# Dense opening in another order: stores, stacks, small items, row maxima and statistics of the first attention layer

## The chip, the cores and the metric

The kernel runs on one core of a Trainium2 chip. The metric is device time in microseconds (us) of one execution. Three timed executions of the kernel before took 1028.35, 1027.26 and 1023.7 us, median 1027.26 us; a fourth, the profiled one, took 1022.73 us, with a span of 1021.0 us between its first and last instruction. All profile rows below are from that fourth execution.

## The reference: two attention layers, each followed by a mixture of experts

The input x is 8 batches of 256 tokens of 256 features; the context has the same shape. Cut to what matters, the reference is:

```python
x = x + L0_xattn(layernorm(x), ctx, ctx, mask, Wq, bq, Wk, bk, Wv, bv, Wo, bo)   # 16 heads of 16, dense, masked
x = x + L0_ffn(layernorm(x))       # 4 experts, the best one per token, gelu
x = x + L1_xattn(layernorm(x), ctx, ctx, Wq, Wk, Wv, Wo)                         # 16 heads, block-sparse
x = x + L1_ffn(layernorm(x))       # 8 experts, the two best, relu, layernorm at the end

def L0_xattn(q, k, v, mask, ...):
    score = einsum(qh, kh); score = where(mask, -1e9, score)
    out = einsum(softmax(score), vh)
    return out @ Wo.T + bo
```

## The kernel before: one opening, then a loop over batches

The program is five phases with a barrier after each: setup, attention of layer 0 (dense), mixture of layer 0, attention of layer 1 (sparse), mixture of layer 1. One function, attention, serves both layers; the flag sparse tells them apart. Nothing is scheduled by a planner: each engine runs its own instruction list in the order in which the code is written, and waits on semaphores. A DMA is issued by SP or ScalarE (ACT) from that list too, so what stands behind a waiting DMA waits with it.

In attention a loop step i handles batch i's probabilities. The scores of a batch are computed twice. scores_q (L1027) makes each head's scores with queries on partitions, and VectorE (DVE) takes their row maxima (maximum, L797, into the tile m). TensorE (PE) turns the maxima (max_turn), DVE splits them in two bf16 rows (max_parts, L803, tile mp), and a DMA lays these rows into the query stack qs (max_rows, L379). scores_k (L1050) then makes the transposed scores with the maximum subtracted inside the matrix product; ACT takes exp; GpSimd (POOL) multiplies by the mask's counts; PE makes outputs; DVE normalises. Step i also computes batch i+1's maxima and prepares batch i+2 (norm_tokens, turn_x, turn_c, queries, keys, splits into three bf16 parts). The parts go to DRAM (store_part, L402, for batch 0; store_parts, L358, for the others) and come back re-laid as stacks (stack_first, L407, for batch 0; stack, L367). For batch 0 the key stack comes back as six DMAs of 128 KB (semaphore k_first) and the query stack as two times six DMAs of 64 KB (stack_lo for heads 0 to 7, stack_hi for heads 8 to 15).

Before the loop stands the opening. It makes batch 0's row maxima (PE's loop of scores_q at L1184), and beside it fifteen small "items" of the mask: PE makes each in one of two PSUM banks (turn_floor L1131, sum_floor L1140, spread_keep L1149) and ACT copies it out (allow L641, unseen_in L645, kept_in L650). An item may start only when the item two places before it has been copied out (function item, L1116). From the unseen items a row per batch goes to DRAM (L442, L448) and comes back into the key stacks (fall_in, L659, issued by ACT). The statistics of x for batches 2 and 3 (take(2), deviations(2)) and for batches 4 to 7 (take(3), deviations(3)) need one square root each on ACT (root, L616). The output bias bo is split in three bf16 rows on DVE (L926 to L936) and stored by SP (L446) into the tile bo3, which project_out uses from step 1 on.

## Time and profile before

| quantity | value |
| --- | --- |
| profiled execution, its span | 1022.73 us, 1021.0 us |
| timed executions | 1023.7 to 1028.35 us, median 1027.26 us |
| PE busy | 831.7 us (81%) |
| DVE busy | 645.3 us (63%) |
| ACT busy | 457.2 us (45%) |
| POOL busy | 424.6 us (42%) |
| mean granted clock of PE | 0.896 of full speed |
| PE busy in tenths, slices 1 to 13 of 25.5 us | 5 4 4 8 9 9 9 9 9 9 9 9 8 |
| DMA moved | 95.10 MB, mean 93 GB/s |

The slices are fortieths of the span. The first three, up to 77 us, are setup and the opening of the dense attention: PE is busy about half of the time there, and 80 to 90% from the fourth slice on, where the loop runs.

### The profile page before, as it was taken

The page shows a single profiled execution, that of the slowest core. Times are in us where ns is not written, and L with a number is a line of the kernel's source. Part 1 is how long each engine was busy: PE and PEld are TensorE (multiplying, and loading weights), DVE is VectorE, ACT ScalarE, POOL GpSimd, SP SyncE. Part 2 cuts the span into 40 slices and gives each one's busy share as a digit, 9 for nine tenths or more (in the row PEclk, how much of TensorE's full clock was granted, in tenths as well). Part 3 has the DMA queues.
Part 4 walks back from the last instruction along what each step waited for, and adds up shares of the span by engine and source line. Part 5 has one row for each costly group of instructions (what it writes and reads, how often), then busy time and mean ns, then how long its engine had stood idle before and what let it go on. Part 6 is the DMA issues. An engine that isn't in the chain of part 4 may idle for free. (4 is left out here: it accounts for less than half of the span.)

```text
span 1021.0 us, 19967 instructions
## 1 busy us (share of the span) xinstructions
PE 831.7 (81%) x6406; PEld 628.1 (62%) x6407; DVE 645.3 (63%) x1350; ACT 457.2 (45%) x763; POOL 424.6 (42%) x412
## 2 busy tenths in 40 slices
PE   5448999999984869999955899999885639999954
PEld 4326656566542859999832566666553639999941
DVE  5456688887733632222258799999976756656657
ACT  4254434444341344444241666666562225555522
POOL 2104676656783022222121355556453015555522
PEclk9678999999997579999975999999997559999987
DMA  6604445445412201111066555554311202222235
GB/s 170 136 23 124 106 105 143 110 126 116 120 43 69 97 27 42 32 41 32 22 119 170 134 137 131 139 142 137 100 45 53 83 22 68 70 70 72 70 113 169
DMA packets 127715, 95.10 MB, mean 93 GB/s; under 512 B 15994, under 2 KB 120607, under 8 KB 127520
## 3 DMA queue, kind: packets, MB, share of 16 engines
q1 hardware_dynamic: 104976, 58.75, 23.3%
q10 hardware_dynamic: 17104, 20.25, 6.0%
q0 software_dynamic: 5568, 15.25, 5.0%
q8 instruction: 37, 0.61, 0.3%
q14 instruction: 30, 0.25, 0.1%
HBM read 66.88 MB, written 26.50 MB: 91 GB/s over the span
## 5 line engine op out<-in xcount | busy, mean ns | idle before, releaser
L719 ACT ACTIVATE a_pt<-ps 128x512 f32<-128x512 f32 x256 | 144.9, 598 | 162.5 <-PE ps L1059 146.0
L477 POOL TENSOR_TENSOR a_pt<-a_pt,a_counts 128x512 int32<-128x512 int32 x128 | 163.8, 1303 | 120.7 <-ACT a_pt L719 120.0
L801 DVE TENSOR_REDUCE a_m<-ps 128x2 f32<-128x512 f32 (+1 forms) x256 | 164.6, 680 | 53.7 <-PE ps L1039 35.7
L1036 PE MATMUL ps<-a_ks,a_qs 96*128 96x256 bf16 x512 | 115.1, 294 | 46.2 <-DVE a_m L801 21.8
L1839 PE MATMUL ps<-f_xsT,f_w 128*128 128x128 f32 x1232 | 150.8, 279 | 0.0
L1839 PEld LDWEIGHTS ps<-f_xsT,f_w 128*128 128x128 f32 x1232 | 146.2, 196 | 0.1
L1869 PE MATMUL ps<-w,f_hT 128*128 x616 | 142.8, 380 | 2.1 <-DVE f_y L1676 1.3
L1869 PEld LDWEIGHTS ps<-w,f_hT 128*128 128x128 f32 x616 | 112.6, 190 | 15.8 <-issue 2.9
L1649 DVE TENSOR_TENSOR f_hT<-ps,f_b 128x512 f32<-128x512 f32 (+1 forms) x58 | 50.2, 866 | 111.0 <-PE ps L1839 109.9
L830 DVE RECIPROCAL a_sums<-a_sums 128x128 f32<-128x128 f32 x128 | 112.8, 919 | 6.4 <-ACT a_out L606 6.4
L1059 PE MATMUL ps<-a_qs,a_ks 99*128 99x256 bf16 (+1 forms) x512 | 94.9, 277 | 18.3 <-ACT a_pt L719 11.0
L1036 PEld LDWEIGHTS ps<-a_ks,a_qs 96*128 96x128 bf16 x512 | 47.1, 101 | 94.5 <-DVE a_m L801 49.6
L1423 POOL DMA_INDIRECT f_xs<-normed,f_source x58 | 59.3, 1023 | 106.9 <-DVE f_source L1642 83.9
L1487 ACT COPY f_w<-w 128x1024 f32 (+1 forms) x58 | 76.6, 1325 | 26.7 <-issue 16.6
L1498 ACT ACTIVATE f_hT<-f_hT 128x512 f32<-128x512 f32 (+1 forms) x58 | 44.7, 770 | 88.8 <-DVE f_hT L1649 88.8
L1059 PEld LDWEIGHTS ps<-a_qs,a_ks 99*128 99x128 bf16 (+1 forms) x512 | 44.5, 99 | 52.6 <-ACT a_pt L719 22.8
L1086 PE MATMUL ps<-a_pt,a_vz 128*32 128x256 f32 x1024 | 70.9, 396 | 5.3 <-POOL a_pt L477 4.0
L1086 PE MATMUL ps<-a_pt,den_ones 128*32 128x256 f32 x1024 | 69.5, 390 | 0.0
L1039 PE MATMUL ps<-floor,identb 128*128 128x256 bf16 (+1 forms) x256 | 67.2, 291 | 0.0
L1438 POOL DMA_INDIRECT results<-f_y,f_target x39 | 40.1, 1027 | 57.4 <-DVE f_y L1676 57.4
L1438 POOL DMA_INDIRECT results<-y_carried,f_target x19 | 18.7, 986 | 104.3 <-DVE y_carried L1678 104.3
L485 POOL TENSOR_TENSOR a_sums<-a_sums,a_times 128x256 f32<-128x256 f32 x32 | 23.2, 726 | 91.9 <-DVE a_sums L830 91.7
(286 smaller groups left out, 1264.4 us busy)
## 6 DMA issues: line engine op xcount, KB each, us to landing
w<-in_L_ffn_W ACTq DMA_DIRECT2D x32, 512.0 KB, 4.1
parts<-a_parts SPq DMA_DIRECT2D x32, 384.0 KB, 3.0
a_qs<-parts SPq DMA_DIRECT2D x192, 64.0 KB, 2.8
a_ks<-parts SPq DMA_DIRECT2D x168, 64.0 KB, 2.9
normed<-f_xn SPq DMA_DIRECT2D x8, 512.0 KB, 3.3
w<-results SPq DMA_DIRECT2D x10, 256.0 KB, 6.5
ctx<-in_ctx SPq DMA_DIRECT2D x8, 256.0 KB, 3.3
ctx_carried<-in_ctx SPq DMA_DIRECT2D x8, 256.0 KB, 4.2
```

Of the source, the lines that this page charges most:

```text
L477: nc.gpsimd.tensor_tensor(bits, bits, counts[p][:, :], ALU.mult).then_inc(s["p"], 1)
L719: nc.scalar.activation(pt[:, n % PB, :], ps_st[:, n % 2, :], ACT.Exp).then_inc(s["p" if sparse else "exp"], 1)
L801: nc.vector.tensor_reduce(dst, src, AX.X, ALU.max).then_inc(s["max"], 1)
L830: nc.vector.reciprocal(quarter, quarter).then_inc(s["rec"], 1)
L1036: op = nc.tensor.matmul(ps_s[:, n % 2, t * S:(t + 1) * S], qs[p][0:SROWS, head(n), t * P:(t + 1) * P], ks[p][0:SROWS, head(n), :], start=T ...
L1039: op = nc.tensor.matmul(ps_s[:, n % 2, t * S:(t + 1) * S], c.identb[:, :], c.floor[:, bass.ds(QT * b + t, 1), :].rearrange("p o k -> p (o ...
L1059: op = nc.tensor.matmul(ps_st[:, n % 2, t * S:(t + 1) * S], ks[p][0:KROWS, head(n), t * P:(t + 1) * P], qs[p][0:KROWS, head(n), :], start= ...
L1086: op = nc.tensor.matmul(out, lhs, rhs, start=start, stop=stop, tile_position=(0, 32 * g), skip_group_check=not sparse)
L1423: nc.gpsimd.indirect_dma_start(out=xs[q][:, :], out_offset=None, in_=xn_dram[:, :], in_offset=bass.IndirectOffsetOnAxis(ap=source[:, j:j + ...
L1487: nc.scalar.copy(w1[p][:, :], c.w1[:, bass.ds(e * (KT * F), KT * F)]).then_inc(s["w1"], 1)
L1839: op = nc.tensor.matmul(ps_h[p][:, f * P:(f + 1) * P], w1[p][:, k * F + f * P:k * F + (f + 1) * P], xsT[p][:, k, :], start=k == 0, stop=k ...
L1869: op = nc.tensor.matmul(ps_y, hT[p][:, f, :], c.w2[:, bass.ds(e * (FT * D) + f * D, D)], start=f == 0, stop=f == FT - 1)
```

## The change: the same work in another order

No arithmetic changes. For the dense layer:

- SP issues both stores of batch 0's parts first, and then the key stack; it stores the first unseen row right after that. It lays out both halves of batch 1's stacks in the opening. The bo store moves from the opening to the end of step 0.
- ACT copies out the three kept items between the splits of batch 1, then makes the floor rows; the other nine items are interleaved one by one with heads 7 to 15 on PE.
- The rows of batch 0's maxima are issued by ACT (first_max_rows, semaphore m_first) instead of SP. This holds for the sparse layer too, where SP also lays out batch 1's second half in the opening.
- DVE takes statistics (2) behind batch 0's maxima, and statistics (3) and the bias split inside step 0. The root for (3) is inside step 0 on ACT. The last split of batch 1's keys (k_low(1)) stands behind head 1's maximum.

```diff
@@ -287,3 +287,3 @@
             bo_part = c.bo_part
-        names += " k_first"
+        names += " k_first m_first"
         first_tiles = (0, QT, 2 * QT, 4 * QT, NT)
@@ -426,6 +426,11 @@
             store_part(0, 1)
-            stack_first(1, slice(0, H), "k_first")
             if sparse:
+                stack_first(1, slice(0, H), "k_first")
                 fetch(2)
-            store_part(0, 0)
+                store_part(0, 0)
+            else:
+                store_part(0, 0)
+                stack_first(1, slice(0, H), "k_first")
+                sp.wait_ge(s["item"], 4)
+                sp.dma_start(c.unseen_dram[0:2].rearrange("(o b) k -> o (b k)", o=1), c.unseen[:, 0:2 * S]).then_inc(s["unseen_out"], 16)
             stack_first(0, slice(0, H // 2), "stack_lo")
@@ -439,9 +444,4 @@
             stack(1, 1, 0)
+            stack(1, 1, 1)
             if not sparse:
-                sp.wait_ge(s["item"], 4)
-                sp.dma_start(c.unseen_dram[0:2].rearrange("(o b) k -> o (b k)", o=1), c.unseen[:, 0:2 * S]).then_inc(s["unseen_out"], 16)
-            max_rows(0, 0)
-            if not sparse:
-                sp.wait_ge(s["bo_step"], 5)
-                sp.dma_start(c.bo3[:, :], bo_part).then_inc(s["bo_out"], 16)
                 sp.wait_ge(s["item"], 16)
@@ -451,3 +451,3 @@
                     load(i + 2, p)
-                if has_max:
+                if has_max and later(i):
                     stack(i + 1, 1 - p, 1)
@@ -458,2 +458,5 @@
                     max_rows(i + 1, 1 - p)
+                if not sparse and not later(i):
+                    sp.wait_ge(s["bo_step"], 5)
+                    sp.dma_start(c.bo3[:, :], bo_part).then_inc(s["bo_out"], 16)
 
@@ -658,2 +661,9 @@
 
+            def first_max_rows():
+
+                for a, split in enumerate(("m_step", "m_parts")):
+                    row = SROWS + a * NC
+                    act.wait_ge(s[split], 1)
+                    act.dma_start(qs[0][row:row + NC, :, :], mp[0:NC * H, a, :]).then_inc(s["m_first"], 16)
+
             def fall_in(b, p):
@@ -677,7 +687,11 @@
                 unseen_in(3, 0)
+                act.wait_ge(s["keep"], 2)
                 high(1, 0, qf, s["qf"], s["q_sent"], s["q_hi"])
+                kept_in(4, 1)
                 middle(1, 0, qf, s["q_rest"], s["q_mid"])
+                kept_in(5, 2)
                 k_high(1)
+                kept_in(6, 3)
                 middle(1, 1, kf, s["k_rest"], s["k_mid"])
-                root(2)
+                floor_rows(2 * QT, NT)
                 count_in(0, 0)
@@ -686,11 +700,8 @@
                 fall_in(1, 1)
-                act.wait_ge(s["keep"], 2)
-                for g in range(1, 4):
-                    kept_in(3 + g, g)
-                floor_rows(2 * QT, NT)
-                for b in range(2, B):
-                    allow(5 + b, b)
                 for g in range(1, 4):
-                    unseen_in(12 + g, g)
-                root(3)
+                    allow(4 + 3 * g, 2 * g)
+                    allow(5 + 3 * g, 2 * g + 1)
+                    unseen_in(6 + 3 * g, g)
+                first_max_rows()
+                root(2)
             if sparse:
@@ -711,2 +722,3 @@
                 root(2)
+                first_max_rows()
                 root(3)
@@ -725,2 +737,4 @@
                         c_out(i + 2, p)
+                    if n == 12 and not sparse and not later(i):
+                        root(3)
                     if n == 4:
@@ -731,4 +745,5 @@
                             act.wait_ge(s["unseen_out"], 32)
-                            act.wait_ge(s["bo_out"], 16)
                             act.wait_ge(s["item"], 16)
+                        if not sparse and later(i):
+                            act.wait_ge(s["bo_out"], 16)
                         load_weights(i)
@@ -805,3 +820,5 @@
                 if later(b):
-                    dve.wait_ge(s["m_rows"], 32 * b)
+                    dve.wait_ge(s["m_first"], 32)
+                if later(b, 2):
+                    dve.wait_ge(s["m_rows"], 32 * (b - 1))
                 n = NC * H
@@ -860,2 +877,16 @@
 
+            def split_bias():
+
+                dve.wait_ge(F["bo"], 16)
+                bo, left = c.bo_row, c.bo_rest
+                nc.vector.tensor_copy(bo_part[:, 0, :], bo).then_inc(s["bo_step"], 1)
+                dve.wait_ge(s["bo_step"], 1)
+                nc.vector.tensor_tensor(left, bo, bo_part[:, 0, :], ALU.subtract).then_inc(s["bo_step"], 1)
+                dve.wait_ge(s["bo_step"], 2)
+                nc.vector.tensor_copy(bo_part[:, 1, :], left).then_inc(s["bo_step"], 1)
+                dve.wait_ge(s["bo_step"], 3)
+                nc.vector.tensor_tensor(left, left, bo_part[:, 1, :], ALU.subtract).then_inc(s["bo_step"], 1)
+                dve.wait_ge(s["bo_step"], 4)
+                nc.vector.tensor_copy(bo_part[:, 2, :], left).then_inc(s["bo_step"], 1)
+
             def deviations(n):
@@ -913,6 +944,2 @@
                 k_rest(1)
-                k_low(1)
-                dve.wait_ge(F["x_rest"], 16)
-                take(2)
-                deviations(2)
             if sparse:
@@ -921,17 +948,12 @@
                 maximum(0, n)
+                if n == 1 and not sparse:
+                    k_low(1)
             max_parts(0)
-            take(3)
-            deviations(3)
-            if not sparse:
-                dve.wait_ge(F["bo"], 16)
-                bo, left = c.bo_row, c.bo_rest
-                nc.vector.tensor_copy(bo_part[:, 0, :], bo).then_inc(s["bo_step"], 1)
-                dve.wait_ge(s["bo_step"], 1)
-                nc.vector.tensor_tensor(left, bo, bo_part[:, 0, :], ALU.subtract).then_inc(s["bo_step"], 1)
-                dve.wait_ge(s["bo_step"], 2)
-                nc.vector.tensor_copy(bo_part[:, 1, :], left).then_inc(s["bo_step"], 1)
-                dve.wait_ge(s["bo_step"], 3)
-                nc.vector.tensor_tensor(left, left, bo_part[:, 1, :], ALU.subtract).then_inc(s["bo_step"], 1)
-                dve.wait_ge(s["bo_step"], 4)
-                nc.vector.tensor_copy(bo_part[:, 2, :], left).then_inc(s["bo_step"], 1)
+            if sparse:
+                take(3)
+                deviations(3)
+            else:
+                dve.wait_ge(F["x_rest"], 16)
+                take(2)
+                deviations(2)
             for i, p, has_max, has_prep in steps(dve):
@@ -952,2 +974,8 @@
                             invert(i - 1, n // 4 + 2, n % 4)
+                    elif n == 10 and not later(i):
+                        take(3)
+                    elif n == 13 and not later(i):
+                        deviations(3)
+                    elif n == 14 and not later(i):
+                        split_bias()
                     elif n == LAST_OUTPUTS + 1 and later(i):
@@ -1052,3 +1080,5 @@
                 if n == 0:
-                    pe.wait_ge(s["m_rows"], 32 * (b + 1))
+                    pe.wait_ge(s["m_first"], 32)
+                    if later(b):
+                        pe.wait_ge(s["m_rows"], 32 * b)
                     if not sparse:
@@ -1093,2 +1123,4 @@
                     pe.wait_ge(s["qf"], qf_count)
+                    if not sparse:
+                        pe.wait_ge(s["bo_out"], 16)
                     if later(b):
@@ -1182,2 +1214,4 @@
                 keys(1, 1)
+                for g in range(1, 4):
+                    spread_keep(3 + g, g)
                 pe.wait_ge(s["k_first"], SLOTS * 16)
@@ -1185,6 +1219,5 @@
                 scores_q(0, 0, n)
-                if not sparse and n in (4, 5, 6):
-                    spread_keep(n, n - 3)
-                if not sparse and n in (9, 11, 13, 15):
-                    turn_floor((n + 5) // 2, (n - 5) // 2)
+                if not sparse and n >= 7:
+                    g, third = divmod(n - 4, 3)
+                    sum_floor(n, g) if third == 2 else turn_floor(n, 2 * g + third)
             if not sparse:
@@ -1193,8 +1226,3 @@
             if not sparse:
-                turn_floor(11, 6)
-                turn_floor(12, 7)
-                for g in range(1, 4):
-                    sum_floor(12 + g, g)
                 pe.wait_ge(s["item"], 16)
-                pe.wait_ge(s["bo_out"], 16)
             pe.wait_ge(s["kmark"], (2 if sparse else 4) * 16)
```

SP in the dense opening, from batch 0's first store on; parts is the DRAM copy, a_ks and a_qs are the key and query stacks. Before:

```order
L404 DMA parts<-a_parts 128x6x256 [waits a0_k_parts]
L411 DMA a_ks<-parts 16x16x256 [waits a0_k_sent]
L411 DMA a_ks<-parts 16x16x256 x5
L404 DMA parts<-a_parts 128x6x256 [waits a0_q_parts]
L411 DMA a_qs<-parts 16x8x256 [waits a0_q_sent]
L411 DMA a_qs<-parts 16x8x256 x5
L411 DMA a_qs<-parts 16x8x256 [waits a0_q_sent]
L411 DMA a_qs<-parts 16x8x256 x5
```

After:

```order
L404 DMA parts<-a_parts 128x6x256 [waits a0_k_parts]
L404 DMA parts<-a_parts 128x6x256 [waits a0_q_parts]
L411 DMA a_ks<-parts 16x16x256 [waits a0_k_sent]
L411 DMA a_ks<-parts 16x16x256 x5
L435 DMA unseen_keys<-w 1x512 [waits a0_item]
L411 DMA a_qs<-parts 16x8x256 [waits a0_q_sent]
L411 DMA a_qs<-parts 16x8x256 x5
L411 DMA a_qs<-parts 16x8x256 [waits a0_q_sent]
L411 DMA a_qs<-parts 16x8x256 x5
```

The query store has moved ahead of the key stack's six DMAs, and the unseen store stands ahead of the query stack.

ACT in the opening, from the last split of batch 1's keys on (a_parts, a_kf); kept, allowed and floor are mask tiles. Before:

```order
L579 CAST a_parts<-a_kf 128x512 [waits a0_k_rest]
L619 ACTIVATE rstd<-mv 128x4 [waits set_cst]
L657 CAST a_counts<-allowed 128x512
L661 DMA a_ks<-unseen_keys 1x16x256 [waits a0_unseen_out]
L661 DMA a_ks<-unseen_keys 1x16x256
L652 CAST kept<-ps 128x512 [waits a0_item_ps,a0_keep]
L652 CAST kept<-ps 128x512 [waits a0_item_ps] x2
L633 ACTIVATE floor<-w,depth 128x256 x12
L643 ACTIVATE allowed<-ps,one 128x512 [waits a0_item_ps] x6
L647 ACTIVATE w<-ps,less 1x512 [waits a0_item_ps] x3
```

After:

```order
L571 ACTIVATE a_kf<-ps,bk 128x256
L578 CAST a_parts<-a_kf 128x512 [waits a0_k_sent,set_eps]
L655 CAST kept<-ps 128x512 [waits a0_item_ps]
L582 CAST a_parts<-a_kf 128x512 [waits a0_k_rest]
L636 ACTIVATE floor<-w,depth 128x256 x12
L660 CAST a_counts<-allowed 128x512
L671 DMA a_ks<-unseen_keys 1x16x256 [waits a0_unseen_out]
L671 DMA a_ks<-unseen_keys 1x16x256
L646 ACTIVATE allowed<-ps,one 128x512 [waits a0_item_ps] x2
L650 ACTIVATE w<-ps,less 1x512 [waits a0_item_ps]
L646 ACTIVATE allowed<-ps,one 128x512 [waits a0_item_ps] x2
L650 ACTIVATE w<-ps,less 1x512 [waits a0_item_ps]
```

The root and the wait for unseen_out stood ahead of the kept items; now the kept items come earlier, the last of them just ahead of the split, and the root stands behind the items and the maxima's rows (not shown, five rows further on).

DVE at the end of step 0 (a_m are maxima, a_mp the split maxima, a_rec and a_oT the normalised outputs, a_xn the next batch's normalised tokens). Before:

```order
L801 TENSOR_REDUCE a_m<-ps 128x2 [waits a0_s_ps] x3
L808 TENSOR_SCALAR a_mp<-ps 16x256 [waits a0_m_rows,a0_mT_ps]
L810 SCALAR_TENSOR_TENSOR a_mp<-ps,a_mp 16x256 [waits a0_m_step]
L819 RECIPROCAL a_rec<-ps 128x256 [waits a0_o_ps]
L823 TENSOR_TENSOR a_oT<-ps,a_rec 128x256 [waits a0_o_step]
L761 TENSOR_SCALAR a_xn<-x,mv,rstd 128x256 [waits set_raw]
L761 TENSOR_SCALAR a_xn<-x,mv,rstd 128x256
L801 TENSOR_REDUCE a_m<-ps 128x2 [waits a0_s_ps,a0_mT_ps]
L801 TENSOR_REDUCE a_m<-ps 128x2 [waits a0_s_ps] x5
```

After:

```order
L94 RECIPROCAL rstd<-rstd 128x8 [waits set_odd,set_cst]
L96 TENSOR_TENSOR newton<-rstd 128x8 [waits set_ones]
L98 SCALAR_TENSOR_TENSOR newton<-newton,mv 128x8 [waits set_ones]
L100 SCALAR_TENSOR_TENSOR rstd<-newton,rstd 128x8 [waits set_ones]
L836 RECIPROCAL a_rec<-ps 128x256 [waits a0_o_ps,set_ones]
L840 TENSOR_TENSOR a_oT<-ps,a_rec 128x256 [waits a0_o_step]
L882 CAST w<-w 1x256 [waits first_bo]
L884 TENSOR_TENSOR w<-w 1x256 [waits a0_bo_step]
L886 CAST w<-w 1x256 [waits a0_bo_step]
L888 TENSOR_TENSOR w<-w 1x256 [waits a0_bo_step]
L890 CAST w<-w 1x256 [waits a0_bo_step]
L776 TENSOR_SCALAR a_xn<-x,mv,rstd 128x256 [waits set_raw]
```

Ahead of these rows of after stand 17 rows of statistics (3) and the two of the split maxima. Four instructions of the deviations now stand ahead of the normalisation, and five of the bias split between it and the next tokens.

## Rows read from the trace of the kernel before

**Rows 1.** Timeline of PE: start, duration, line, tiles, [idle before, releaser].
```profile
41.65 0.37 PE L1036 MATMUL ps<-a_ks,a_qs 96*128 96x256 bf16 x1 [9.15 <-DMA a_qs<-parts]
...
57.98 0.61 PE L1152 MATMUL ps<-w,ones 128*128 128x512 bf16 x1 [6.57 <-ACT kept L652]
...
80.18 0.63 PE L1059 MATMUL ps<-a_qs,a_ks 99*128 99x256 bf16 x2
...
112.96 0.38 PE L1059 MATMUL ps<-a_qs,a_ks 99*128 99x256 bf16 x2
```

**Rows 2.** Timeline of SP's DMA issues in the dense opening.
```profile
30.18 0.45 SPq L404 DMA_DIRECT2D parts<-a_parts  x1
36.55 5.51 SPq L411 DMA_DIRECT2D a_qs<-parts  x12
...
53.86 0.29 SPq L442 DMA_DIRECT2D unseen_keys<-w  x1
...
74.70 0.84 SPq L446 DMA_DIRECT2D bo<-w  x1
```

**Rows 3.** Timeline of DVE, dense opening and end of step 0.
```profile
26.13 0.69 DVE L343 TENSOR_TENSOR a_parts<-a_qf,a_parts 128x512 bf16<-128x512 f32 x1 [0.87 <-ACT a_parts L579]
...
42.08 1.40 DVE L854 BATCH_NORM_STATS2 stat<-x 128x6 f32<-128x256 f32 x4
...
45.24 1.29 DVE L801 TENSOR_REDUCE a_m<-ps 128x2 f32<-128x512 f32 x2
...
65.51 1.29 DVE L801 TENSOR_REDUCE a_m<-ps 128x2 f32<-128x512 f32 x2 [0.52 <-PE ps L1039]
...
68.10 2.69 DVE L854 BATCH_NORM_STATS2 stat<-x 128x6 f32<-128x256 f32 x8
...
72.86 0.28 DVE L928 CAST w<-w 1x256 bf16<-1x256 f32 x1
...
74.60 0.72 DVE L761 TENSOR_SCALAR a_xn<-x,mv,rstd 128x256 f32<-128x256 f32 x2
...
106.58 1.76 DVE L819 RECIPROCAL a_rec<-ps 128x256 f32<-128x256 f32 x1 [3.43 <-PE ps L1086]
...
108.71 2.54 DVE L761 TENSOR_SCALAR a_xn<-x,mv,rstd 128x256 f32<-128x256 f32 x2
```

**Rows 4.** Timeline of ACT, dense opening and end of step 0.
```profile
57.34 1.07 ACT L652 CAST kept<-ps 128x512 bf16<-128x512 f32 x2 [12.49 <-issue]
...
59.11 4.89 ACT L633 ACTIVATE floor<-w,depth 128x256 bf16<-128x256 uint8 x12
...
71.94 1.28 ACT L719 ACT_TABLE_LOAD   x1
...
106.64 1.68 ACT L719 ACTIVATE a_pt<-ps 128x512 f32<-128x512 f32 x3 [3.33 <-PE ps L1086]
```

**Rows 5.** Windows: stretch, busy of each engine, granted clock, DMA share, GB/s.
```profile
30.00:32.00 2.00, 1.49 (x7) 1.34 (x8) 0.45 (x3) 0.00 (x0) 0.00 (x0) 1.00 1.26 122
...
58.00:60.00 2.00, 2.00 (x9) 1.16 (x9) 0.52 (x1) 1.79 (x5) 0.00 (x0) 0.50 0.03 8
...
62.00:64.00 2.00, 1.88 (x19) 1.27 (x16) 1.59 (x3) 2.00 (x7) 0.00 (x0) 1.00 0.00 0
```

**Rows 6.** Timeline of POOL at the end of step 0.
```profile
107.31 5.06 POOL L477 TENSOR_TENSOR a_pt<-a_pt,a_counts 128x512 int32<-128x512 int32 x4 [1.57 <-ACT a_pt L719]
```

**Rows 7.** Timeline of SP in the sparse opening: the last first-half stack, the context load.
```profile
548.96 2.79 SPq L376 DMA_DIRECT2D a_ks<-parts  x6
...
554.40 0.46 SPq L355 DMA_DIRECT2D ctx_carried<-in_ctx  x1
```

**Rows 8.** Timeline of PE in the sparse opening.
```profile
557.64 0.61 PE L1059 MATMUL ps<-a_qs,a_ks 104*128 104x256 bf16 x2 [2.79 <-DMA a_qs<-a_mp]
...
559.92 1.06 PE L984 MATMUL ps<-ident,ctx_carried 128*128 128x128 f32 x4
```

**Rows 9.** Tile ctx_carried: the context loads of the sparse layer, issue to landing.
```profile
DMA to landing us min/median/max: 3.5/4.2/6.3
```

More of the change, by code:

```diff
@@ L731, in _ @@
                             act.wait_ge(s["unseen_out"], 32)
+                            act.wait_ge(s["item"], 16)
+                        if not sparse and later(i):
                             act.wait_ge(s["bo_out"], 16)
-                            act.wait_ge(s["item"], 16)
                         load_weights(i)
```

## The prediction

> **What bounds the kernel now.** I read the slices of the page first: PE is half busy up to about 77 us and 80 to 90% busy after that, so the opening is where reordering can pay. Then I followed PE's timeline through the opening and asked of each long idle time what ended it [rows 1]. Head 0's maxima scores start at 41.65, after 9.15 us of waiting for the query stack. PE stops again for 6.57 us before 57.98, waiting for a kept item from ACT. The first scores of the loop's second kind (scores_k of step 0) start at 80.18, those of step 1 at 112.96. From there on the steps repeat, each started by the one before, so a time saved before 80.18 should reach the end unless something in the loop takes it back.
>
> SP's timeline shows why the first wait is long [rows 2]: the query store is issued at 30.18, behind six key stack DMAs, and the query stack at 36.55. DVE's shows that the query parts were ready at 26.82 (26.13 + 0.69), and that statistics (2) stand between 42.08 and the first maximum at 45.24 [rows 3]. The stall before 57.98 starts on SP: the first unseen row is stored at 53.86, behind the stacks of batch 1; ACT waits for it, and copies out the kept items only from 57.34 on, after 12.49 us of idling [rows 2, 4]. At the end of the opening DVE does statistics (3) from 68.10 and the bias split from 72.86; SP stores the bias at 74.70 and PE waits for that store [rows 2, 3].
>
> **The change part by part.** All times are of the profiled execution.
>
> 1. Start of head 0. The query store can leave at about 26.9 instead of 30.18. SP is done with the key stack at about 30.1, the small unseen store costs 0.29, so the query stack's first DMA can leave at 30.5 instead of 36.55 [rows 2]. Before, head 0 started 5.1 us after that issue (41.65 - 36.55): that gives 35.6. But the key stack (768 KB by the code) stands in the same queue, and with it the DMA engines show 122 GB/s at a share over 1, that is, they are full [rows 5]. The key stack and the query store together were through at 36.55; the first half of the query stack (384 KB) at 122 GB/s behind them takes 3.2 us more, 39.8. The query store now starts 3.3 us earlier, partly in a time in which the queue was empty; I allow 1.5 us for that: 38.2. The bounds are 35.6 and no gain. I take 38.2, near the full queue: 3.4 us gained.
>
> 2. First maximum. It began 3.6 us after head 0's start (45.24 - 41.65), as DVE did statistics (2) for 3.16 us. Now one head's matmuls, about 1.0 us by estimate, stand there: 2.5 us gained [rows 1, 3].
>
> 3. Sixteen maxima. From 45.24 to 66.80 (65.51 + 1.29) they took 21.6 us [rows 3]. The stall of 6.57 goes, since the kept items come before head 0 now; k_low(1) adds 0.69 (the same operation as at 26.13). In the stall PE lost its clock: 0.50 was granted in 58 to 60, 1.00 in 62 to 64 [rows 5]; without it I estimate 0.3 us less for each of four heads, 1.3 in all. The nine items with heads 7 to 15 must find ACT free: it has the floor rows (4.89) and two small DMAs behind its last split, and I count it free at about 44, when head 7 comes [rows 4]. Sum: 7.2 us gained. Bounds: with every head at DVE's 0.645, 10.6; with all nine items on the path at half clock (0.42 each), 3.4.
>
> 4. From the last maximum to scores_k. Before 13.4 us (80.18 - 66.80). Now: split of the maxima 1.30 (68.10 - 66.80), statistics (2) 3.16, next tokens 0.72 (74.60), two maxima of batch 1 1.29 and one head 1.0: 7.5 [rows 3]. The maxima's rows, issued by ACT, travel beside that: in the sparse opening PE had them 3.2 us after SP had issued both (557.64 against 554.40, its next DMA) [rows 7, 8], and here DVE needs over 5 us. The table load for exp (1.28) lies in the same time, as it lay before [rows 4]. Gain 5.9; bounds 4 and 7.
>
> So scores_k of step 0 starts 3.4 + 2.5 + 7.2 + 5.9 = 19.0 us earlier, at 61.2.
>
> 5. What step 0 gets. Statistics (3) take 3.5 us on DVE, of which the time until the normalisation is free: DVE idled 3.43 before 106.58 [rows 3]. The root on ACT stands behind head 12's exp, the first of three that take 1.68 from 106.64 [rows 4]: it ends at about 107.2, then a table load 1.28 and the root 0.2, 108.7. The deviations, 0.9, then come before the normalisation, which starts at 109.6 instead of 106.58; it takes 2.1 (108.71 - 106.58), the bias split 1.7 (74.60 - 72.86), so the next tokens start at 113.5 instead of 108.71. These gate step 1's maxima: 4.8 us lost. Lower bound 3.0: tokens take 2.54 beside POOL's masks and 0.72 without them, and the masks may be over. Upper bound 8: the five operations of the split, each behind a mask. The second table load, back to exp, adds 1.28 to heads 13 to 15 only; PE waits for these less than for DVE.
>
> At this place the Trainium skill (ScalarE: Activation LUTs, What ACT_TABLE_LOAD costs) gives 1.28 us for a load and as much again for draining, 2.66 for each switch; the load at 71.94 took 1.28, and no drain shows in this row [rows 4]. By that rule the root would come 1.4 us later, and the sum below would be 1.4 smaller.
>
> 6. Step 0 on SP. The bias store waits for the split, and the context load of batch 3 stands behind it, 8 us later than before. With 4.2 us to land (the sparse loads' median [rows 9]) it arrives as PE comes to it: 0.5 us lost, 0 to 1.5.
>
> 7. Sparse layer. Between the last stack of the first half, issued until 551.75 (548.96 + 2.79), and the load of the next context at 554.40 SP waited for the maxima and issued their rows; now twelve stack DMAs of 5.5 us in all (as at 36.55) stand there instead, and the load leaves at 557.3 and lands at 561.5 or 3.5 us on, 560.8 [rows 2, 7, 9]. PE took it at 559.92 [rows 8]. I take 1.3 us lost, 0 to 2.
>
> Sum: 19.0 - 4.8 - 0.5 - 1.3 = 12.4 us gained: 1010.3 against the profiled 1022.73. That execution is the fastest of the four known; the median of the timed three is 4.5 above it, the mean of all four 1025.5. From that mean 1013 follows, which is what I predict; from the median it would be 1014.9.
>
> **The rivals.**
>
> A. The query stack does not queue behind the key stack (35.6), and the heads go at nearly DVE's pace, 2.5 us more than in part 3. Another 5 us: 1008. For it: the query stack's own twelve DMAs were limited by issue (5.51 us). Against: the full engines in 30 to 32.
>
> B. Most of it is given back: no gain in part 1, 8 in part 5, 1.5 and 2 in the last two. 19.0 - 3.4 - 8 - 1.5 - 2 = 4 gained, 1021.5. For it: PE, DVE and ACT all wait on that one root in step 0.
>
> C. Slower: DVE's moved work is blocked by POOL. Beside the masks (four in 5.06 us from 107.31 [rows 6]) the two token operations took 1.27 each instead of 0.36, 0.9 more. If each of the 26 instructions moved into step 0 (8 + 8 + 1 of statistics, 4 of deviations, 5 of the split) waits so, that is 23.7 us: 12.4 - 23.7 = 11.3 slower, 1037. It decides from 12.4/26 = 0.48 us each. Against: POOL idles in that stretch too, and most of the 26 run before 107.31. The Trainium skill (SBUF — State Buffer, Who interferes with whom) says that a DVE operation with at most one SBUF input outside the two-port modes does not meet POOL at all, which would spare the statistics; no row here has them beside masks.
>
> D. The drain of part 5's rule: 1.4 less gained, and as much again if the switch back also holds up DVE through PE: 9.6 gained, 1016.
>
> E. The opening is earlier, but the loop ends as before, as something in it (the weights' loads, POOL) sets its end: 1025. Against: no such wait shows between the steps.
>
> **How the numbers follow.** Forecast 0.58, A 0.15, B 0.13, C 0.04, D 0.06, E 0.04. About 0.5% (5 us) is what a measurement of this kernel can tell from no change. Forecast, A, D and half of B are faster by more: 0.86 with rounding. The other half of B and E are within: 0.10. C is slower: 0.04. The range runs from A against the profiled execution (1022.73 - 17.4 = 1005, and one more for the bounds of part 3) to B (1021); what it leaves out is mostly C and E.
>
> **What would show it.** Head 0 on PE at 38 (36 to 41); no PE wait over 3 us between it and the last maximum, which ends near 54; scores_k of step 0 near 61; next tokens of step 1 about 14 us earlier than 108.71; two table loads on ACT inside step 0; a PE wait of about 1 us for the context in the sparse opening. Head 0 staying at 41, DVE's bias split over 4 us, or PE waiting for items on ACT would each show a step wrong.

## The result: 0.6% faster, about half of the gain that was forecast

| kernel | executions | median us | range us |
| --- | --- | --- | --- |
| before | 5 | 1025.36 | 1023.70 to 1028.35 |
| changed | 5 | 1019.55 | 1017.40 to 1022.77 |

The ratio is 0.9941, with a 95% interval of 0.9913 to 0.997. The change gained 5.8 us, where 12.4 were forecast. The time lies inside the range (1004 to 1021), near its upper end.

The profiled execution of the changed kernel is its slowest (1022.77 us, span 1021.1), and that of the kernel before was its fastest. So the two spans are equal, and what the traces show stage by stage must be set against the medians. To do that I profiled the changed kernel a second time (e4 below: 1018.78 us, span 1017.1).

First PE in the changed kernel, through the dense opening and step 0: start, duration, line and operation, and in brackets the idle time before it and what ended that.

```profile
40.22 0.37 PE L1064 MATMUL ps<-a_ks,a_qs 96*128 96x256 bf16 x1 [6.99 <-DMA a_qs<-parts]
...
59.91 0.39 PE L1064 MATMUL ps<-a_ks,a_qs 96*128 96x256 bf16 x1 [4.30 <-DVE a_m L816]
...
61.59 0.64 PE L1089 MATMUL ps<-a_qs,a_ks 99*128 99x256 bf16 x2
...
91.75 0.61 PE L1089 MATMUL ps<-a_qs,a_ks 99*128 99x256 bf16 x2 [3.04 <-ACT a_pt L731]
...
99.01 0.38 PE L1089 MATMUL ps<-a_qs,a_ks 99*128 99x256 bf16 x2
...
101.06 0.66 PE L1012 MATMUL ps<-ident,ctx 128*128 128x128 f32 x4 [1.23 <-DMA ctx<-in_ctx]
```

These rows answer [rows 1]. Head 0 starts at 40.22 instead of 41.65. The stall of 6.57 us is gone: no wait of a microsecond stands between head 0 and the last maximum. scores_k of step 0 (L1089) starts at 61.59 instead of 80.18, 18.6 us earlier, but scores_k of step 1 at 99.01 instead of 112.96, 14.0 earlier: step 0 gave 4.6 back. DVE on the same stretch:

```profile
41.27 0.69 DVE L816 TENSOR_REDUCE a_m<-ps 128x2 f32<-128x512 f32 x1 [5.36 <-PE ps L1067]
...
51.97 2.10 DVE L816 TENSOR_REDUCE a_m<-ps 128x2 f32<-128x512 f32 x3 [0.19 <-PE ps L1067]
...
55.38 1.38 DVE L871 BATCH_NORM_STATS2 stat<-x 128x6 f32<-128x256 f32 x4
...
86.09 0.84 DVE L876 TENSOR_SCALAR mv<-mv 128x8 f32<-128x8 f32 x1
...
89.89 0.20 DVE L94 RECIPROCAL rstd<-rstd 128x8 f32<-128x8 f32 x1 [2.19 <-ACT rstd L622]
...
90.73 1.76 DVE L836 RECIPROCAL a_rec<-ps 128x256 f32<-128x256 f32 x1
...
93.23 1.38 DVE L884 TENSOR_TENSOR w<-w 1x256 f32<-1x256 f32 x1
94.64 1.25 DVE L886 CAST w<-w 1x256 bf16<-1x256 f32 x1
95.92 0.41 DVE L888 TENSOR_TENSOR w<-w 1x256 f32<-1x256 f32 x1
...
96.58 0.72 DVE L776 TENSOR_SCALAR a_xn<-x,mv,rstd 128x256 f32<-128x256 f32 x2
```

Against [rows 3]: the maxima run from 41.27 to 54.07 (51.97 + 2.10), 12.8 us instead of 21.6. Statistics (2) now stand behind them (55.38). At the end of step 0 the deviations wait until 89.89 for ACT's root, and the bias split delays the next tokens to 96.58. ACT there:

```profile
87.67 0.60 ACT L731 ACTIVATE a_pt<-ps 128x512 f32<-128x512 f32 x1 [3.20 <-PE ps L1116]
88.28 1.28 ACT L622 ACT_TABLE_LOAD   x1
89.58 0.21 ACT L622 ACTIVATE rstd<-mv 128x8 f32<-128x8 f32 x1
89.81 1.28 ACT L731 ACT_TABLE_LOAD   x1
91.10 1.09 ACT L731 ACTIVATE a_pt<-ps 128x512 f32<-128x512 f32 x2
```

Two table loads of 1.28 us stand round the root, as forecast; [rows 4] has one such load.

The lead of the dense layer lasted: the last residual was 12.3 us earlier (309.13 against 321.41), and head 0 of the sparse opening 11.3 us earlier. It was lost right behind that. The sparse opening on PE, first before, then changed:

```profile
539.32 1.01 PE L1036 MATMUL ps<-a_ks,a_qs 96*128 96x256 bf16 x4 [6.20 <-DMA a_qs<-parts]
```

```profile
528.04 1.01 PE L1064 MATMUL ps<-a_ks,a_qs 96*128 96x256 bf16 x4 [7.00 <-DMA a_qs<-parts]
...
548.39 0.61 PE L1089 MATMUL ps<-a_qs,a_ks 104*128 104x256 bf16 x2 [1.20 <-DMA a_qs<-a_mp]
...
553.90 1.12 PE L1012 MATMUL ps<-ident,ctx_carried 128*128 128x128 f32 x4 [4.04 <-DMA ctx_carried<-in_ctx]
```

With [rows 8] for before: from head 0 to scores_k of step 0 it took 18.3 us (557.64 - 539.32) and now takes 20.4; from head 0 to the turn of the context 20.6 (559.92 - 539.32) and now 25.9. PE waits 4.04 us for `ctx_carried<-in_ctx`. The lead shrank from 11.3 to 6.0 us here, and 6 is what the medians show. SP in the changed kernel tells why:

```profile
535.60 4.17 SPq L376 DMA_DIRECT2D a_qs<-parts  x6
539.82 2.79 SPq L376 DMA_DIRECT2D a_ks<-parts  x6
542.65 3.21 SPq L376 DMA_DIRECT2D a_qs<-parts  x6
545.90 2.81 SPq L376 DMA_DIRECT2D a_ks<-parts  x6
548.75 0.43 SPq L355 DMA_DIRECT2D ctx_carried<-in_ctx  x1
```

The load leaves at 548.75, 20.7 us behind head 0; before it left 15.1 us behind it (554.40 - 539.32, [rows 7]). Twelve stack DMAs (542.65 and 545.90) stand ahead of it now.

In the first profiled pair another 5.3 us are lost in the sparse steps: SP's stores of sparse step 5 stand at 708.94 against 709.66, a lead of 0.7. In the second profile of the same kernel they stand at 704.15, a lead of 5.5. So that part is the variation from one execution to another, and the loss in the opening is the kernel's.

### The profile page after: what moved, and what is told of

Same layout as the page of the kernel before. It is cut to its first block and busy times, and to the rows that moved or that the text cites. A ratio compares the mean times of both kernels' runs of the same rounds, so it can differ in the third digit from the quotient of the medians.

```text
span 1021.1 us, 19984 instructions
## 1 busy us (share of the span) xinstructions
PE 832.5 (82%) x6405; PEld 629.7 (62%) x6407; DVE 647.0 (63%) x1350; ACT 460.1 (45%) x765; POOL 424.0 (42%) x412
## 5 line engine op out<-in xcount | busy, mean ns | idle before, releaser
L1089 PE MATMUL ps<-a_qs,a_ks 99*128 99x256 bf16 (+1 forms) x512 | 95.8, 280 | 20.9 <-ACT a_pt L731 14.0
L1089 PEld LDWEIGHTS ps<-a_qs,a_ks 99*128 99x128 bf16 (+1 forms) x512 | 44.8, 99 | 55.1 <-ACT a_pt L731 25.8
```

What stands on the lines that cost most here:

```text
L1089: op = nc.tensor.matmul(ps_st[:, n % 2, t * S:(t + 1) * S], ks[p][0:KROWS, head(n), t * P:(t + 1) * P], qs[p][0:KROWS, head(n), :], start= ...
```

## The experiments

Theory 1 was that the sparse opening loses the time, through the context load behind the stacks. The rivals were that it goes in the steps behind, or that the rows on ACT are late. The first four kernels tell these apart.

### e4: the changed kernel again

> The changed kernel, not altered, on the same chip as the three others and with a second profile of its own. Its first profiled execution was the slowest of five (1022.77 against 1017.40 to 1019.94), and its sparse steps 1 to 3 took 2.6, 0.7 and 1.3 us longer than those of the kernel before. Theory 1: the wait for the context (4.04 us in the sparse opening) shows again, the longer steps 1 to 3 mostly do not. Rival 2: steps 1 to 3 are again longer than 27.2 to 28.2 us by 4 us or more in all. Time: 1019 to 1020.

Measured: 1018.78 us (7 executions, ratio 0.9937, 0.9914 to 0.996). PE's wait for the context was 3.61 us; sparse steps 1 to 3 took 28.3, 27.5 and 28.2 us by the issue of SP's stores, before 27.2, 27.5 and 28.2, and 29.8, 28.2 and 29.5 in the first profile. Theory 1's wait is there in both profiles; of rival 2's longer steps 1.1 us is left, in step 1.

### e2: the sparse layer as before

```diff
             stack(1, 1, 0)
-            stack(1, 1, 1)
+            if sparse:
+                max_rows(0, 0)
+            else:
+                stack(1, 1, 1)
...
-                if has_max and later(i):
+                if has_max and (sparse or later(i)):
                     stack(i + 1, 1 - p, 1)
```

(and first_max_rows, with its waits, in the dense layer alone)

> The changed kernel with its sparse layer as in the kernel before (maxima's rows of batch 0 issued by SP, second half of batch 1's stacks inside step 0); the dense layer keeps the change. Theory 1: the whole lead of the dense layer, 11.3 us at head 0 of the sparse opening, passes through: 1013.5 to 1014 us, 5 to 6 under the changed kernel. Rival 2: the sparse steps take it back all the same, 1019 to 1020. In both the sparse head 0 starts at about 528.

Measured: 1012.8 us (ratio 0.9874, 0.9846 to 0.9903). The dense part of the change alone gains 11.5 us; the sparse part costs 6.0 to 6.8, by either median of the changed kernel. In its trace head 0 starts at 528.29, and:

```profile
547.32 0.61 PE L1097 MATMUL ps<-a_qs,a_ks 104*128 104x256 bf16 x2 [1.34 <-DMA a_qs<-a_mp]
...
549.01 1.11 PE L1017 MATMUL ps<-ident,ctx_carried 128*128 128x128 f32 x4
```

The turn follows head 0 by 20.7 us again, with no wait for the context.

### e3: the kernel before with the sparse part alone

```diff
             stack(1, 1, 0)
+            if sparse:
+                stack(1, 1, 1)
...
                 root(2)
+                first_max_rows()
                 root(3)
```

(both in the sparse layer alone, without SP's rows of batch 0 and the stacks in step 0 there)

> The kernel before with the sparse part of the change alone (maxima's rows of batch 0 issued by ACT, second half of batch 1's stacks ahead of the next context load). Theory 1: head 0 of the sparse opening starts where it did (about 539.3), the turn of the context about 5 us later than 559.92, and the whole is 4 to 6 us slower than the kernel before: about 1030. Rival 2 (nothing wrong with the sparse opening itself): within 1.5 us of the kernel before. My prediction's part 7 said 1.3 us slower, 0 to 2.

Measured: 1029.61 us (12 executions, ratio 1.0052, 1.0034 to 1.0071): 5.4 us slower than before. Head 0 came at 539.91, the turn at 564.06 after a wait of 2.96 for the load: 24.2 us behind head 0, 3.6 more than before. By SP's stores of sparse step 0 the loss has grown to 4.8 us (577.17 - 539.91 against 32.4 before); the runs do not settle where the other 0.6 arises.

### e1: the load ahead of the stacks

```diff
             stack(1, 1, 0)
+            if sparse:
+                load(2, 0)
             stack(1, 1, 1)
...
-                if has_prep:
+                if has_prep and (not sparse or later(i)):
                     load(i + 2, p)
```

> The changed kernel, but in the sparse layer alone SP issues the context load of batch 2 ahead of the second half of batch 1's stacks (twelve DMAs) instead of behind it. Theory 1 (the context load is what the sparse opening loses): the load leaves near 542.6 instead of 548.75, PE turns the context at about 549.7 instead of 553.90, its wait of 4.04 us goes, and the whole kernel gains 4 to 5 us on the changed one: about 1015 us. Rival 2 (the loss arises later, in the sparse steps, where stacks and weight loads meet): the turn is earlier, but the steps stretch until the same end, 1019 to 1020. Rival 3 (the rows of the maxima on ACT are late, not the load): scores_k of step 0 stays the last, gain under 1 us.

Measured: 1015.79 us (ratio 0.9918, 0.9891 to 0.9944). The context is in time, and by the medians 3.0 to 3.8 us come back: close to the 4 to 5 of theory 1, and not the whole loss of 6. What is late next:

```profile
548.51 0.61 PE L1091 MATMUL ps<-a_qs,a_ks 104*128 104x256 bf16 x2 [1.42 <-DMA a_qs<-a_mp]
...
549.77 1.06 PE L1014 MATMUL ps<-ident,ctx_carried 128*128 128x128 f32 x4
```

The rows of the maxima. Their scores start 20.6 us behind head 0 (548.51 - 527.96), as late as in the changed kernel (20.4), where e2 has 19.0. That is part of rival 3, and it left the question whether ACT or the stacks beside them make the rows late. Little of that delay is left further on: SP's stores of sparse step 0 come 33.3 us behind head 0 in e1 (561.24 - 527.96) and 32.7 in e2 (561.03 - 528.29), against 38.0 in the changed kernel (566.06 - 528.04) and 32.4 before (571.76 - 539.32). So the late load is most of the loss in the opening, and most of the 3.0 us between the medians of e1 and e2 has no place in these traces.

### e9 and e10: who makes the rows late

In e9 the stacks follow the load inside step 0, and the rows stay on ACT:

```diff
             stack(1, 1, 0)
-            stack(1, 1, 1)
+            if not sparse:
+                stack(1, 1, 1)
...
-                if has_max and later(i):
+                if has_max and (sparse or later(i)):
                     stack(i + 1, 1 - p, 1)
```

> The changed kernel, with the second half of batch 1's stacks back in step 0 of the sparse layer (behind the next context load, as in the kernel before), while the maxima's rows of batch 0 stay on ACT in both layers. It differs from e1 in that the stacks stand behind the load and behind nothing else of the opening, and from e2 only in who issues the rows. Theory 1 (the twelve stack DMAs cost twice: the load waits behind them in SP's list, and rows and load land later as the DMA engines are shared; the rows on ACT cost nothing): rows land within 5 us of their issue instead of 6.6, scores_k of step 0 starts 19 us behind head 0 as in e2, and the time is that of e2: 1012 to 1013.5. Rival 2 (the rows on ACT are what e1 had left to lose): 1015 to 1016, as e1.

Measured: 1017.39 us (ratio 0.9908, 0.9873 to 0.9943; single executions from 1007.5 to 1020.0). My expectation was wrong: it overlooked that SP's own rows had held the stacks back. Without them SP sends the stacks at once, so e9 has the order of e1. e10 holds them:

```diff
+                if sparse and not later(i):
+                    sp.wait_ge(s["m_first"], 32)
                 if has_max and (sparse or later(i)):
                     stack(i + 1, 1 - p, 1)
```

> The kernel of e9 (sparse layer: load ahead of the second half of batch 1's stacks, rows of the maxima on ACT), with SP holding those twelve stack DMAs back until the rows have landed. My expectation for e9 missed that SP, no longer waiting for the maxima itself, sends the stacks at once: the rows landed 7.4 us after their issue there, and the time was 1017.4. Theory 1 (the rows are late because the stacks share the DMA engines with them): the rows land within 5 us, scores_k of step 0 starts about 19 us behind head 0 instead of 21.2, and the time is that of e2, 1012 to 1014, unless the held stacks are late for step 1 in turn. Rival 2 (rows issued by ACT are slow in themselves): they land late again, 1016 to 1018.

Measured: 1012.61 us (ratio 0.9882, 0.9858 to 0.9906), the time of e2, with the rows on ACT. ACT's issues, PE's scores and the DMA engines' busy share (tenths in 40 slices from 535 to 553), e9 first:

```profile
541.19 1.86 ACTq L668 DMA_DIRECT2D a_qs<-a_mp  x2
...
548.55 0.61 PE L1090 MATMUL ps<-a_qs,a_ks 104*128 104x256 bf16 x2 [3.94 <-DMA a_qs<-a_mp]
...
DMA  1540014444454455489899999999999632200000
```

```profile
541.74 1.86 ACTq L670 DMA_DIRECT2D a_qs<-a_mp  x2
...
546.63 0.60 PE L1092 MATMUL ps<-a_qs,a_ks 104*128 104x256 bf16 x2 [1.78 <-DMA a_qs<-a_mp]
...
DMA  9453100444544444445932200000545154445545
```

In e9 the engines are full (8 and 9) from 542.7 to 549 and the rows' scores start 7.4 us after the issue; in e10 the share falls to 0 at 545.4, and they start after 4.9. The other traces agree. Where the stacks leave ahead of the rows or right with them (both profiles of the changed kernel, e1, e3, e9), it is 5.9 to 7.4 us from the rows' issue to their scores; where the stacks come later (the kernel before, e2, e5 to e8, e10), it is 4.4 to 5.0, whether SP or ACT issues the rows. So rival 2 is excluded, and the mechanism of theory 1 is there: the twelve stacks delay the load in SP's list, and the rows on the DMA engines. What the second delay costs in time is not settled. By SP's stores of sparse step 0, e9 is 2.0 us later than e10 (34.5 against 32.5 behind head 0); the medians differ by 4.8, but the intervals overlap, and the rest arises in the sparse steps, whose length varies between executions (e4). The Trainium skill (DMA: Bandwidth & Descriptors, Issuing engines are not separate DMA queues) says that DMAs of ScalarE, SyncE and GpSimd run on the same 16 engines and interleave. The trace agrees: moving the rows to ACT's queue freed SP, not the engines.

### e5, e6 and e7: what step 0 costs

Step 0 took 4.6 us longer than before, close to the forecast sum. These kernels, on e2's base, ask whether its terms add up as I had added them. e5:

```diff
                 q_rest(1)
+                split_bias()
                 q_low(1)
...
                 mark_rows()
+                sp.wait_ge(s["bo_step"], 5)
+                sp.dma_start(c.bo3[:, :], bo_part).then_inc(s["bo_out"], 16)
```

> The kernel of e2 (dense layer changed, sparse layer as before), with DVE's bias split moved from the end of step 0 into the opening, behind q_rest of batch 1 where DVE idles 2.36 us, and SP's bias store behind the mark rows. Theory 1 (the five operations of the split, 3.7 us in the changed kernel as two of them run beside POOL's masks, stand on the path of step 1's maxima): the next tokens of step 0 start 3 to 3.7 us earlier against scores_k of step 0, and the whole gains 3 us on e2's 1012.8: about 1010. Rival 2 (step 0's end is held by ACT's two table loads and the root, with the split in their shadow): gain under 1 us, 1012 to 1013.

Measured: 1011.91 us (ratio 0.9862, 0.9835 to 0.989), not to be told from e2. Rival 2 was right: step 0 still took 37.6 us (scores_k from 61.42 to 99.01). DVE and PE at its end, and the engines' busy time in two stretches of 2 us, with PE's granted clock, DMA share and GB/s at the end of the row:

```profile
92.97 1.69 DVE L777 TENSOR_SCALAR a_xn<-x,mv,rstd 128x256 f32<-128x256 f32 x2
97.11 2.79 DVE L817 TENSOR_REDUCE a_m<-ps 128x2 f32<-128x512 f32 x4 [2.46 <-PE ps L1070]
...
91.86 0.61 PE L1095 MATMUL ps<-a_qs,a_ks 99*128 99x256 bf16 x2 [3.04 <-ACT a_pt L732]
92.40 1.94 PE L1122 MATMUL ps<-a_pt,a_vz 128*32 128x256 f32 x16
94.11 1.93 PE L1122 MATMUL ps<-a_pt,den_ones 128*32 128x256 f32 x16
95.97 0.39 PE L1067 MATMUL ps<-a_ks,a_qs 96*128 96x256 bf16 x1
...
92.00:94.00 2.00, 2.00 (x18) 0.79 (x20) 1.97 (x4) 0.89 (x2) 2.00 (x2) 0.50 0.13 38
94.00:96.00 2.00, 2.00 (x21) 0.62 (x14) 0.66 (x1) 0.00 (x0) 1.79 (x2) 0.50 0.48 138
```

The tokens start 3.6 us earlier than in the changed kernel (92.97 against 96.58), but step 1's maxima still start at 97.11, as DVE waits 2.46 us for PE. PE had waited 3.04 us for the exps that stand behind ACT's table loads; behind that wait it was granted half its clock (0.50), and the outputs ahead of the next scores took 3.6 us (92.40 to 95.97), where the kernel before took 1.9 (108.10 to 109.97).

e6, with the statistics early:

```diff
                 k_rest(1)
+                dve.wait_ge(F["x_rest"], 16)
+                take(2)
+                take(3)
...
             max_parts(0)
...
+                deviations(2)
+            deviations(3)
...
                 fall_in(1, 1)
+                root(2)
+                root(3)
```

(their old places in the opening and in step 0 empty)

> The kernel of e2, with the sums of statistics (2) and (3) in DVE's idle time ahead of head 0 (5.4 us in the changed kernel), their roots on ACT behind the fall rows, and both groups' deviations behind batch 0's maxima: nothing of the statistics and no table load of ScalarE is left in step 0; the bias split stays there. Theory 1: the opening gains 1.5 us (3.1 of statistics behind the maxima against 1.6), step 0 gains another 1 to 1.5: 1010. Rival 2 (the table loads and the root hold step 0's end): step 0 gains 3 to 4 on its own, 1007.5 to 1008.5. Head 0 of the dense opening is not to move in either.

Measured: 1008.23 us (ratio 0.9833, 0.9805 to 0.9861). The opening gained 2.0 us (scores_k at 59.39 against 61.38 in e2), step 0 1.7 (35.3 against 37.0). The time is that of rival 2, but the gain in step 0 is nearer to theory 1. PE is early now, and waits for DVE, whose bias split stands ahead of step 1's tokens:

```profile
87.58 1.05 PE L1120 MATMUL ps<-a_pt,den_ones 128*32 128x256 f32 x16
...
93.31 0.28 PE L1065 MATMUL ps<-a_ks,a_qs 96*128 96x256 bf16 x1 [3.68 <-DVE a_m L817]
```

e7 is both:

> The kernel of e2 with both moves of e5 and e6. Theory 1: step 0 from its scores_k to step 1's falls from 37.4 to about 32.8 us, as in the kernel before, and the opening gains 1.5: 6 us on e2 in all, about 1006.5. Rival 2: the two moves cover each other only in part (the sum of e5 and e6 is more than this), or something else in step 0, a context load or a stack, is late next: 1008 to 1009.

Measured: 1004.03 us (ratio 0.9798, 0.9768 to 0.9827), the fastest kernel of the study, 2.0% faster than before. Step 0 took 32.8 us, as before the change:

```profile
60.21 0.63 PE L1091 MATMUL ps<-a_qs,a_ks 99*128 99x256 bf16 x2
...
88.17 1.07 PE L1118 MATMUL ps<-a_pt,a_vz 128*32 128x256 f32 x16
89.05 1.05 PE L1118 MATMUL ps<-a_pt,den_ones 128*32 128x256 f32 x16
...
91.97 0.28 PE L1063 MATMUL ps<-a_ks,a_qs 96*128 96x256 bf16 x1 [0.88 <-DVE a_m L816]
...
93.03 0.38 PE L1091 MATMUL ps<-a_qs,a_ks 99*128 99x256 bf16 x2
```

The outputs run at full clock (1.07 and 1.05 us, granted clock 1.00), and the wait for DVE is 0.88 us. By the medians e5 gains 0.9, e6 4.6 and both 8.8 us on e2: the moves gain more together than apart. The traces show the same at SP's stores of dense step 5, at 238.52 in e2: e5 has them 0.1 us later (238.62), e6 3.5 earlier (234.99), e7 6.5 earlier (232.07). What e7 gains beyond that arises behind the dense layer and cannot be put down to the two moves: the mixture behind it, the same code in all kernels, took 182.5 us in e2 and 180.8 in e7. Two paths lead to step 1's first maxima, one over ACT's table loads, the exps, PE's wait and its slower outputs, the other over DVE's normalisation, bias split and tokens. In the changed kernel they end within half a microsecond of each other (scores from 95.86 on PE, tokens at 96.58 on DVE), and the later one decides.

### e8: the key stack first again

```diff
             else:
-                store_part(0, 0)
                 stack_first(1, slice(0, H), "k_first")
+                store_part(0, 0)
```

> The kernel of e2, with the key stack issued ahead of the query store again in the dense opening, as in the kernel before; the unseen store stays behind both. Theory 1 (as the traces show, head 0 came only 1.4 us earlier by both stores first, since the query stack queues behind the key stack): 1 to 2 us slower than e2, about 1014.3. Rival 2 (my prediction's part 1: 3.4 us): 1016. Rival 3 (the head's start is set by the DMA engines, whatever the order): same as e2.

Measured: 1013.78 us (ratio 0.9885, 0.9854 to 0.9916), 1.0 above e2, which these intervals do not tell from nothing. Its trace has head 0 at 41.59, e2's at 40.53. That excludes no rival by the time alone, but the 1.1 us in the trace fit theory 1, not the 3.4 of my part 1. Over all the traces head 0 starts at 39.92 to 40.99 with both stores first (nine traces) and at 41.59 to 41.86 with the key stack first (the kernel before, e3, e8). In e8 the difference does not last: scores_k of step 1 starts at 97.98, in e2 at 98.37.

## Why the prediction was half right

By the prediction's own parts, on the profiles (plus is time lost):

| part | forecast | measured | from |
| --- | --- | --- | --- |
| 1, head 0 | -3.4 | -1.4 | 41.65 to 40.22 |
| 2, first maximum | -2.5 | -2.5 | 3.59 to 1.05 behind head 0 |
| 3, sixteen maxima | -7.2 | -8.8 | 21.56 to 12.80 |
| 4, to scores_k of step 0 | -5.9 | -5.9 | 13.38 to 7.52 |
| 5, step 0 | +4.8 | +4.6 | 32.78 to 37.42 |
| 6, the context of batch 3 | +0.5 | +1.2 | PE's wait before 101.06 |
| 7, sparse opening | +1.3 | +5.3 | 20.60 to 25.86 behind head 0 |

The step that failed is part 7. The mechanism was named, its size was not: 5.3 us in the trace, 6.0 to 6.8 by the medians of e2 and the changed kernel, against bounds of 0 to 2. With part 7 taken out, the forecast was 13.7 and e2 measured 11.5. Two errors make the difference of 4.0 between forecast and trace. First, I took the issue times of the stacks as they were in the kernel before: the first six took 4.17 us, where they had taken 2.69 before (from 546.23), the twelve took 6.0 instead of 5.5, and the first of all left 0.6 later against head 0, so the load left 5.6 us later against head 0, not 2.9. The first six took 3.4 to 4.2 us in all ten traces with the dense change, and 2.69 in the two without it (before, e3); why is open. In e3 the load left 3.8 us later and the turn came 3.6 later. Second, the load landed 5.2 us after its issue (553.90 - 548.75), not 3.5 to 4.2, which I had from all the sparse loads together. The stacks ahead of it do not explain that: the load of this place landed after 4.5 us before, and after 5.2 in e2, where the twelve stand behind it. The bound of 2 us left room for neither error. Besides, I priced the stacks for the load alone, and they delay the rows too (e1, e9, e10); in the changed kernel that delay of 2.1 us (20.4 against 18.3) is hidden behind the load's.

Part 1 was off by 2 us: the query stack took 6.12 us to issue, and head 0 came 9.7 us behind its first DMA (40.22 - 30.49), where I had taken 7.7. The key stack ahead of it held it longer than my allowance. The DMA engines of the changed kernel are busy without a break from 27 to 40.5 us (first line, tenths in 40 slices from 0 to 60), where before they were half idle while the query stack came in (second line, DMA share 0.49):

```profile
DMA  0499999999800000358999999997139744445444
```

```profile
38.00:40.00 2.00, 0.00 (x0) 0.00 (x0) 0.69 (x1) 1.96 (x4) 0.00 (x0) 0.50 0.49 141
```

Part 3 gained 1.6 us more than forecast, inside its bounds. That the first four parts came to 18.6 against 19.0 is these two errors cancelling, which is luck.

Part 5 had the right total partly by luck, from a sum along DVE alone. The bias split took 3.8 us (92.86 to 96.65) instead of 1.7, and the tokens behind it 0.72 instead of 2.54 (beside the masks [rows 3]), as POOL's masks were over by then (91.77 + 3.97 = 95.74): 2.1 more and 1.8 less. So the tokens started 12.1 us earlier than before (96.58 against 108.71), not 14. Its sentence that PE waits for the exps less than for DVE was wrong: PE waited 3.04 us for them and lost its clock, so a second path ended as late (e5). Rival B came closer in its result (1021.5) than the forecast, but not by its terms: it had no gain in part 1, 8 us for part 5 and 3.5 for parts 6 and 7, which measured 1.4, 4.6 and 6.5.

The rows of the table add up to 7.5 us gained. Besides these, 1.2 us were lost between step 2 (exp of head 0 at 132.09 against 144.60, 12.5 earlier) and the sparse head 0 (11.3 earlier), and the rest of the way to the median's 5.8 is within what executions of one kernel differ by.

Rival C's mechanism is there, at a few instructions. Beside POOL's masks the eps addition (86.09) took 0.84 us where it takes 0.17 alone, and two of the split's operations 1.38 and 1.25 where they take 0.41 and 0.28 to 0.33. The eight statistics took 2.70 us beside masks (82.67) and 2.69 without them (68.10 in the kernel before). The Trainium skill (SBUF — State Buffer, Who interferes with whom) says that an operation of DVE with at most one SBUF input outside the two-port modes does not meet GpSimd, and that casts, tensor_scalar and a tensor_tensor with both inputs in SBUF can; by that rule the statistics are spared and the split need not be, and the trace agrees. The price of rival C, 0.9 us for each of 26 instructions, did not come: these three paid it.

Rival D (the drain) is excluded: in step 0 the root starts at 89.58, 0.02 us behind the table load (88.28 + 1.28), and the exp 0.01 us behind the second (89.81 + 1.28). The loads themselves start 0.01 us behind the exp (87.67 + 0.60) and 0.02 behind the root (89.58 + 0.21). The 1.38 us of draining that the Trainium skill (ScalarE: Activation LUTs, What ACT_TABLE_LOAD costs) adds to each switch shows in none of these gaps. Rival A would have needed head 0 at 35.6. Rival E is refuted by e2.

## What to carry to other kernels

A function that serves two layers changes both: price the edit in each from that layer's own rows, and try the change with one layer put back. When a DMA is sent ahead of others, count whom it delays twice, in the list of the engine that issues it and on the DMA engines, which all queues share. Where two chains end at the same place, remove both in one experiment as well as each alone, as each hides the other's price.

## What the runs showed that I had not expected

- Two small DMAs issued by ACT (the maxima's rows) came 4.9 us after their issue with SP's stacks held back, and 7.4 us after it beside twelve stack DMAs of 64 KB. A second queue gave them no way past.
- A wait can shield a transfer. SP's own wait for the maxima kept the stacks off the DMA engines until the rows were out; when another engine issued the rows, the wait went, and so did the shield (e9).
- The sparse steps of one kernel vary from one execution to the next (steps 1 to 3: 84.0 and 87.6 us for the changed kernel), so that a single pair of profiles showed no gain at all where the medians show 5.8 us.
- PE's granted clock fell from 1.00 (e5, 88 to 90) to 0.50 (92 to 96) behind a wait of 3.04 us in the middle of a busy step. The outputs behind it took 3.6 us instead of 1.9, so the wait cost some 4.7.
